# A product-key memory kernel: a second pair of chunks per unit summed by transfers, one bend on VectorE, the causal mask added on TensorE

### What does this kernel compute?

```
def _L0_ffn_ref(x, Wq_pk, pk_keys, Wq, keys_table, values_table, Wo):
    # 8 heads, 64 x 64 product keys, top 16 of 16 x 16 candidate sums
    def _pk(x, Wq_pk, pk_keys):
        q = (x @ Wq_pk).reshape(b, n, P, HEADS, DIM_KEY).transpose(2, 0, 1, 3, 4)
        sim = jnp.einsum('pbnhd,pkhd->pbnhk', q, pk_keys)
        scores, idx = jax.lax.top_k(sim, PK_TOPK)
        index = (idx[0][..., :, None] + (idx[1] * NUM_KEYS)[..., None, :]).reshape(...)
        score = (scores[0][..., :, None] + scores[1][..., None, :]).reshape(...)
        final_scores, pk_idx = jax.lax.top_k(score, FINAL_TOPK)
        return jax.nn.softmax(final_scores, axis=-1), jnp.take_along_axis(index, pk_idx, axis=-1)
    q = (x @ Wq).reshape(b, n, HEADS, DIM) * DIM ** (-0.5)
    kv_scores, indices = _pk(x, Wq_pk, pk_keys)
    k = jnp.einsum('bnhk,bnhkd->bnhd', kv_scores, keys_table[ind])
    v = jnp.einsum('bnhk,bnhkd->bnhd', kv_scores, values_table[ind])
    sim = jnp.where(causal, jnp.einsum('bihd,bjhd->bhij', q, k), neg)
    out = jnp.einsum('bhij,bjhd->bhid', jax.nn.softmax(sim, axis=-1), v)
    return out.transpose(0, 2, 1, 3).reshape(b, n, HEADS * DIM) @ Wo
```

### What does the change do?

A second pair, 13, is loaded and summed by transfers like the one at 10, which moves to 6; VectorE's ring has five buffers for its 14 pairs. The bend of pair 10 is done by VectorE. The causal mask is added in PSUM by a matmul with the identity, in place of an addition on VectorE. The copy of the transposed probabilities goes from ScalarE to VectorE. The transposed thresholds go to another half of the `side` buffer.

```diff
-RING = 6
+RING = 5
-D_MOVED = 10
+D_MOVED = (6, 13)
+D_BENT = 10
-J_RAW, J_SIMS, J_LOGITS, J_ROWS, J_PROBST, J_ATTEND = 1, 5, 8, 11, 18, 22
-A_RAW, A_Q, A_V, A_PROBS, A_ROWS_OUT, A_OVER, A_PROBST = 3, 4, 8, 9, 10, 10, 13
-V_ACC, V_LOGITS, V_DEN, V_Y = 5, 9, 15, 1
+J_RAW, J_SIMS, J_LOGITS, J_ROWS, J_PROBST, J_ATTEND = 1, 5, 8, 11, 18, 24
+A_RAW, A_Q, A_V, A_PROBS, A_ROWS_OUT, A_OVER = 3, 4, 8, 9, 10, 10
+V_ACC, V_LOGITS, V_PROBST, V_DEN, V_Y = 5, 9, 14, 15, 1
...
-        moved = sb("moved", [P, 2, BLK])
+        moved = [sb(f"moved{x}", [P, 2, BLK]) for x in range(len(D_MOVED))]
...
+        own = [d for d in range(PAIRED) if d not in D_MOVED]
         def sums(u, d):
-            return u * (PAIRED - 1) + d + 1 - (d >= D_MOVED)
+            return u * len(own) + sum(x <= d for x in own)
+        def bends(u, d):
+            return u * (PAIRED - 1) + d + (d < D_BENT)
         def buffer(u, d):
-            return moved if d == D_MOVED else weight[(sums(u, d) - 1) % RING]
+            return moved[D_MOVED.index(d)] if d in D_MOVED else weight[(sums(u, d) - 1) % RING]
...
                     load_a(u, 4)
                     load_a(u, 5)
-                    load_moved(u)
+                    load_moved(u, 0)
                     if u + 2 < UNITS:
                         store_scores(u + 2)
                     load_a(u, 6)
                     load_a(u, 7)
+                    load_moved(u, 1)
...
                 for u in range(UNITS + 1):
                     if u < UNITS:
                         pool.wait_ge(q["thr_added"], 16 * (u + 1))
-                        add_moved(u)
+                        for x in range(len(D_MOVED)):
+                            add_moved(u, x)
                     if u + 1 < UNITS:
                         add_thresholds(u + 1)
...
                     if n >= 2:
-                        pe.wait_ge(q["logits_ready"], n - 1)
+                        pe.wait_ge(q["v_ready"], n - 1)
...
-                    nc.tensor.transpose(side[0:2 * TILES, 0:P], pack[:].rearrange("p a t -> p (a t)"), ident[:]
+                    nc.tensor.transpose(side[0:2 * TILES, HALF:HALF + P], pack[:].rearrange("p a t -> p (a t)"), ident[:]
...
+                    mm(side[:, 0:HALF].rearrange("p (t k) -> p t k", t=TILES), ident_r[:],
+                       spread(causal[:], 1, TILES), start=True, stop=False)
                     for t in range(TILES):
                         at = [slice((2 * t + i) * SEQ, (2 * t + i + 1) * SEQ) for i in range(2)]
                         for i in range(2):
                             last = mm(side[half(i), t * SEQ:(t + 1) * SEQ],
-                                      qT[:, w % 2, at[i]], accS[0:D, at[i]], start=True, stop=True)
+                                      qT[:, w % 2, at[i]], accS[0:D, at[i]], start=False, stop=t == TILES - 1)
...
                 def exp_bent(k):
-                    act.wait_ge(q["bent"], k + 1)
                     u, d = divmod(k, PAIRED)
+                    if d == D_BENT:
+                        act.wait_ge(q["bent_dve"], u + 1)
+                    else:
+                        act.wait_ge(q["bent"], bends(u, d))
...
                     for d in range(PAIRED):
                         k = u * PAIRED + d
-                        bend(k)
+                        if d != D_BENT:
+                            bend(k)
                         if k > 0:
                             exp_bent(k - 1)
...
-                        if d == A_PROBST and u > 0:
-                            copy_probsT(u - 1)
...
+                def bend_here(u):
+                    w = buffer(u, D_BENT)
+                    dve.wait_ge(q["sum_dve"], sums(u, D_BENT))
+                    v_.scalar_tensor_tensor(w[:], w[:], STEEP, w[:], ALU.mult, ALU.min).then_inc(q["bent_dve"], 1)
...
                 def softmax_in(w):
                     dve.wait_ge(q["logits_ps"], w + 1)
                     logits = side[:, 0:HALF].rearrange("p (t k) -> p t k", t=TILES)
+                    s.did(v_.reduce_max(top1[:], logits, axis=AX))
+                    s.settle()
                     if w > 0:
                         dve.wait_ge(q["probsT_ps"], w)
-                    s.did(v_.tensor_tensor(probs[:], logits, spread(causal[:], 1, TILES), ALU.add))
-                    s.settle()
-                    s.did(v_.reduce_max(top1[:], probs[:], axis=AX))
-                    s.settle()
-                    v_.tensor_tensor(probs[:], probs[:], spread(top1[:], 2, SEQ), ALU.subtract
+                    v_.tensor_tensor(probs[:], logits, spread(top1[:], 2, SEQ), ALU.subtract
                                      ).then_inc(q["logits_ready"], 1)
+                def copy_probsT(w):
+                    dve.wait_ge(q["probsT_ps"], w + 1)
+                    if w > 0:
+                        dve.wait_ge(q["y_ps"], w)
+                    v_.tensor_copy(probsT[:], side[:].rearrange("p (a k) -> p a k", a=2)[:, :, 0:HALF // 2]
+                                   ).then_inc(q["probsT_ready"], 1)
...
-                        if d != D_MOVED:
+                        if d not in D_MOVED:
                             add_tiles(u, d)
+                        if d == D_BENT:
+                            bend_here(u)
...
+                        if d == V_PROBST and u > 0:
+                            copy_probsT(u - 1)
```

More of the change, by code:

```diff
@@ L521, in memory @@
         wq_all = sb("wq_all", [P, 2, HEADS * D], F32R)
-        causal = sb("causal", [P, SEQ])
+        causal = sb("causal", [P, SEQ], F32R)
+        ident_r = sb("ident_r", [P, P], F32R)
         acc = [core.ps(f"acc{i}", [P, BLK], scope) for i in range(2)]
@@ L530, in memory @@
             rows_ps rows_ready rows_out thr_added rden_in q_ps q_ready
-            sum_dve moved_in moved_sum bent w_ready w_used acc_scaled
+            sum_dve bent bent_dve w_ready w_used acc_scaled
             v_ps v_ready logits_ps logits_ready probs_ready probsT_ps probsT_ready
@@ L536, in memory @@
         b_in = [core.sem(f"b_in{j}") for j in range(B_TILES)]
+        moved_in = [core.sem(f"moved_in{x}") for x in range(len(D_MOVED))]
+        moved_sum = [core.sem(f"moved_sum{x}") for x in range(len(D_MOVED))]
         table_in = [core.sem(f"table_in{i}") for i in range(QUARTERS)]
@@ L583, in _ @@
                     split(nc, s, wq_all, wq_in[:])
+                    s.did(nc.vector.tensor_copy(ident_r[:], ident[:]))
                     dve.wait_ge(q["masks_made"], 1)
@@ L681, in load_b, with load_moved @@
                                  ).then_inc(b_in[j], 16)
-                def load_moved(u):
+                def load_moved(u, x):
                     if u > 0:
-                        sp.wait_ge(q["w_used"], (u - 1) * PAIRED + D_MOVED + 1)
+                        sp.wait_ge(q["w_used"], (u - 1) * PAIRED + D_MOVED[x] + 1)
                     for low in range(2):
-                        j = 2 * pair(D_MOVED)[1] + low
-                        sp.dma_start(moved[:, low], spread(sT_all[u % 3, j * B_ROWS:(j + 1) * B_ROWS, :], 1, A_ROWS)
-                                     ).then_inc(q["moved_in"], 16)
+                        j = 2 * pair(D_MOVED[x])[1] + low
+                        sp.dma_start(moved[x][:, low],
+                                     spread(sT_all[u % 3, j * B_ROWS:(j + 1) * B_ROWS, :], 1, A_ROWS)
+                                     ).then_inc(moved_in[x], 16)
                 def store_scores(v):
@@ L761, in _, with add_moved @@
                 add_thresholds(0)
-                def add_moved(u):
-                    i = pair(D_MOVED)[0]
-                    pool.wait_ge(q["moved_in"], 32 * (u + 1))
+                def add_moved(u, x):
+                    i = pair(D_MOVED[x])[0]
+                    pool.wait_ge(moved_in[x], 32 * (u + 1))
                     for low in range(2):
-                        pool.dma_start(moved[:, low],
+                        pool.dma_start(moved[x][:, low],
                                        spread(sT_all[u % 3, NK + i * A_ROWS:NK + (i + 1) * A_ROWS, :], 0, B_ROWS),
-                                       accum_op=ALU.add).then_inc(q["moved_sum"], 16)
+                                       accum_op=ALU.add).then_inc(moved_sum[x], 16)
                 for u in range(UNITS + 1):
@@ L949, in copy_rows @@
                         act.wait_ge(q["rows_out"], 16 * n)
-                    a.copy(tok_rows[:], side[0:2 * TILES, 0:P]).then_inc(q["rows_ready"], 1)
+                    a.copy(tok_rows[:], side[0:2 * TILES, HALF:HALF + P]).then_inc(q["rows_ready"], 1)
                 def copy_queries(v):
@@ L968, in exp_probs @@
                     a.activation(probs[:], probs[:], ACT.Exp).then_inc(q["probs_ready"], 1)
[L970 to L975, removed]
                 def bend(k):
                     u, d = divmod(k, PAIRED)
-                    if d == D_MOVED:
-                        act.wait_ge(q["moved_sum"], 32 * (u + 1))
+                    if d in D_MOVED:
```

(11 more changed lines are left out.)

### What does the profiler show before the change?

How to read it: one execution, slowest core, us unless ns; L and a number is a source line. 1 busy time by engine, 2 the same in 40 slices (tenths; PEclk the granted TensorE clock), 3 DMA queues, 4 the chain that set the end, 5 groups by cost and what they waited for, 6 DMA issues and landing times. The chain is left out here.

```text
span 5130.2 us, 62854 instructions
## 1 busy us (share of the span) xinstructions
PE 4577.6 (89%) x21253; PEld 2383.7 (46%) x21253; DVE 4471.6 (87%) x12293; ACT 4235.4 (83%) x2922; POOL 371.5 (7%) x352
## 2 busy tenths in 40 slices
PE   4469999999999999999999999999999998234998
PEld 3334444444444444444444444444444444234997
DVE  5589999999999999999999999999999995775776
ACT  2259999999999999999999999999999998112443
POOL 0000000000000000000000000000000000121011
PEclk9989999999999999999999999999999999556998
DMA  5256667666766666666667666766666664000000
GB/s 137 65 137 154 154 156 171 158 156 154 171 157 157 156 167 152 152 156 165 153 156 170 167 150 159 165 168 154 154 162 164 158 155 94 1 0 13 5 7 7
DMA packets 220820, 672.09 MB, mean 131 GB/s; under 512 B 24097, under 2 KB 58226, under 8 KB 219346
## 3 DMA queue, kind: packets, MB, share of 16 engines
q1 hardware_dynamic: 196946, 584.18, 44.9%
q0 software_dynamic: 23552, 83.90, 10.0%
HBM read 631.81 MB, written 69.74 MB: 137 GB/s over the span
## 5 line engine op out<-in xcount | busy, mean ns | idle before, releaser
L899 PE MATMUL acc<-weight,table 128*128 128x512 f32 x7680 | 3424.9, 600 | 22.4 <-ACT weight L991 22.4
L1038 DVE TENSOR_TENSOR weight<-tile_a,tile_b 128x2048 f32<-128x2048 f32 x960 | 2207.2, 2300 | 204.7 <-DMA tile_a<-sT_all 108.8
L899 PEld LDWEIGHTS acc<-weight,table 128*128 128x128 f32 x7680 | 1445.8, 192 | 1727.4 <-issue 1667.5
L984 ACT ACTIVATE weight<-weight 128x2048 f32<-128x2048 f32 x960 | 1823.5, 1900 | 47.3 <-DVE weight L1038 45.8
L991 ACT ACTIVATE weight<-weight 128x2048 f32<-128x2048 f32 x960 | 1820.4, 1896 | 0.0
L1638 ACT ACTIVATE hidden<-ps_h,b1e 128x512 f32<-128x512 f32 x256 | 169.0, 688 | 180.5 <-PE ps_h L1557 180.3
L1583 PEld LDWEIGHTS ps_e<-w,hidden 128*128 128x128 f32 x2048 | 269.1, 200 | 13.8 <-ACT hidden L1638 0.9
L1583 PE MATMUL ps_e<-w,hidden 128*128 128x64 f32 x2048 | 270.6, 281 | 0.4 <-ACT hidden L1638 0.4
L142 ACT ACTIVATE norm_std<-norm_sumsq,eps 128x8 f32<-128x8 f32 x40 | 12.0, 301 | 279.0 <-DVE norm_sumsq L139 278.8
L899 PE MATMUL acc<-moved,table 128*128 128x512 f32 x512 | 230.3, 592 | 0.2 <-ACT moved L991 0.2
L1051 DVE MATCH_REPLACE8 rest<-listed,sims 128x64 f32<-128x64 f32 x1024 | 207.5, 214 | 0.0
(11 more groups left out here) (208 smaller groups left out, 4047.8 us busy)
## 6 DMA issues: line engine op xcount, KB each, us to landing
tile_a<-sT_all SPq DMA_DIRECT2D x512, 512.0 KB, 7.9
tile_b<-sT_all SPq DMA_DIRECT2D x256, 512.0 KB, 8.5
moved<-sT_all SPq DMA_DIRECT2D x128, 512.0 KB, 7.7
moved<-sT_all POOLq DMA_DIRECT2D x128, 512.0 KB, 8.6
sT_all<-sT SPq DMA_DIRECT2D x64, 512.0 KB, 5.1
rdenB<-rows_all SPq DMA_DIRECT2D x64, 512.0 KB, 13.6
table_sorted<-in_table SPq DMA_DIRECT2D x16, 1024.0 KB, 11.3
table<-table_sorted SPq DMA_DIRECT2D x32, 512.0 KB, 6.3
```

Of the source, the lines that this page charges most:

```text
L899: last = mm(acc[u % 2][:, cc], table[:, jp, i, low, :], buffer(u, d)[:, low, cc], start=c == 0, stop=c == CHUNKS - 1)
L984: a.activation(buffer(u, d)[:], buffer(u, d)[:], ACT.Prelu, alpha=STEEP).then_inc(q["bent"], 1)
L1038: v_.tensor_tensor(weight[n % RING][:], spread(tile_a[i % A_RING][:], 1, 2), tile_b[:, 2 * jp:2 * jp + 2], ALU.add).then_inc(q["sum_dve"], 1)
```

### How long did it take before?

| | before |
|---|---|
| median of 3 executions (lowest to highest) | 5129.99 us (5116.79 to 5141.44) |
| profiled execution: time, span, granted clock | 5132.06 us, 5130.2 us, 0.95 |
| PE busy | 4577.6 us (89%) |
| DVE busy | 4471.6 us (87%) |
| ACT busy | 4235.4 us (83%) |
| POOL busy | 371.5 us (7%) |
| 2,000 to 2,247 us: PE, DVE, ACT busy | 241.22, 231.22, 240.08 us |
| the same stretch: granted clock, share of the transfer engines | 0.99, 0.67 |
| transfers, mean over the span | 131 GB/s |
| DVE sums L1038: 960, mean | 2,300 ns |
| ACT bends L984 and Exps L991: 960 each, mean | 1,900 and 1,896 ns |

### What was predicted before the run?

A loop of transfers and ACT work through pair 6 was to bound the unit: 49.2 plus 17.2 is 66.4 us, taken as 64.6, 1.4 above 63.2; times 64, 90 us more, so 5,220 us, range 5,055 to 5,340.

### Faster or slower?

The kernel now needs 7.9% more time.

| | before | changed |
|---|---|---|
| median (lowest to highest) | 5126.44 us (5116.79 to 5141.44), 6 executions | 5528.05 us (5524.38 to 5542.85), 6 executions |
| ratio | | 1.0787, 95% interval 1.0766 to 1.0807 |
| span and granted clock of the profiled execution | 5130.2 us, 0.95 | 5522.5 us, 0.93 |
| from one unit's bend of a given transferred pair to the next unit's, mean of 63 | 62.80 us (pair 10) | 68.86 us (pair 6) |

The change costs 402 us. The memory stage has 64 units, and 64 times the 6.06 us by which a unit grew in the profiled executions is 388 us, so nearly all of it lies there.

The account below looks back on a forecast made before the run.

Parts of the forecast that it names:

- the 1.8 us taken off the loop of dependences: Memory stage: B tiles issued earlier may take up to 3 us off the 66.4 us loop; 64.6 us was taken.
- the wait ahead of the transpose that it counted as gone: PE at the thresholds' transpose (L827): moved to columns without logits, it loses its wait, 1.6 us a unit.
- ScalarE must wait for pair 6: ACT's bend of pair 6: load at 2086.87, sum landed about 2105.1, but the old kernel bent pair 6 at 2101.37.
- A loop closes: Memory stage: rows copy to landed sum 49.2 us, then ACT from bend 6 to next rows copy 17.2, together 66.4 us.
- The mask matmul returns 0.37 us.: PE, per unit: adding the mask by matmul costs about 0.37 us, as four matmuls of that size took 1.50 us.
- TensorE alone would allow about 62.0 us a unit.: PE in the memory stage: 63.2 less 1.6 for the wait plus 0.4 for the mask, about 62.0 us a unit.
- The base unit is 63.2 us.: Memory stage before the change: 64 units in about 4,050 us, some 63.2 us each.
- The rival that the extra transfers slow the kernel by bandwidth: Follow-up forecasts, memory stage: the extra 2 MB of transfers per unit slow everything by contention, 5,500 us or more; no chance given.
- That the ring of five costs by itself: Follow-up forecast, DVE's ring: DVE waits over 2 us per unit for buffers, 5,200 us or more; no chance given.

### Why the prediction had the sign right and the size wrong

The forecast was 5,220 us, 90 us slower; measured were 5528.05 us, 402 us slower, outside the range. The steps that failed are the 1.8 us taken off the loop of dependences that it had added up, and the wait ahead of the transpose that it counted as gone.

The main cause is the pair of chunks summed by transfers at place 6, whose load stayed behind the sixth A tile. From the issue of the load to the pair's bend (ScalarE's Prelu on it) it takes 18.2 us, and ScalarE reaches that bend sooner. Put into the old kernel alone, place 6 for place 10 cost 319 us (5446.79 against 5127.33). With pair 9 in place of 6 the changed kernel took 5129.73 us (ratio to the kernel before 1.0002), and with pair 6 kept but its load issued ahead of A tile 4 it took 5067.94 us (ratio 0.9907).

Point by point:

- *ScalarE must wait for pair 6, since its sum lands about 18 us after its load goes out.* Right: from 2118.04 to 2136.27 it took 18.23 us, and ScalarE sat idle 397 us ahead of the transferred pairs over the run. In the old kernel it never waited for one.
- *A loop closes: rows copy, thresholds, A tiles, load, sum, bend, rows copy: 66.4 us.* Right: with the transpose later one round of it measured 66.95 us (66.4 us in the mean), and in the old kernel with pair 6 67.32 us, ScalarE having one bend more there. The prediction then took off 1.8 us ("B tiles issued earlier may take up to 3 us off") and used 64.6 us. That was the first step that failed, a guess that no row carried: A tiles to load measured 21.4 us with the transpose later, against 24.85 us in the old kernel, but rows copy to A tiles grew from 6.15 us to 9.1, so half a microsecond was gained, and the load to its bend took 1.0 us more (19.24 against 18.23). Without the guess the forecast would have been about 5,335 us (3.2 us more than its base on each of 64 units), within its range and still 193 us short.
- *PE's wait ahead of the transpose goes.* The second step that failed, and the larger one (the first is worth about 115 us, 1.8 us in 64 units; this one about 161). The transpose no longer waits for VectorE's subtraction but for ScalarE's copy of the values, and with ScalarE held up at pair 6 that wait is 3.7 us a unit over the run (4.06 us in the round that was read), where the forecast had taken off 1.6 us. The wait lies on a second, longer loop that the prediction did not see: VectorE's sum of pair 12, the load, bend 6, values copy, transpose, products of pairs 6 and 7, and by the ring of five again the sum of pair 12, 68.36 us. With the transpose four chunks later the kernel took 5366.79 us, 161 us less. In a kernel without the late pair the step holds in part: with the transpose alone moved to the other half of the buffer the old kernel gained 49 us, the wait falling from 12.8 to 7.8 us in 493 us.
- *The change of head* had no term. In seven of 63 rounds, where tables are loaded ahead of pair 6, the round was 76.32 us against 67.93 us in the others, 59 us in all; in the old kernel the same seven cost 5 us, with the transpose later 16 us, with the load of pair 6 issued early 12 us.
- *TensorE's clock* had no term. After the wait ahead of the transpose the granted clock fell to 0.57, and the eight matmuls of pair 6 took 6.30 us against 3.60 us. These 2.7 us lie inside the second loop. The old kernel had a little of this: after a wait of 3.56 us at the transpose the next 28 matmuls took 13.43 us, without a wait 12.18 us. The Trainium skill, in "TensorE: Matmul & The Clock Gate", Part 1: The HAM clock gate, describes two levels of TensorE's clock, 1.2 and 2.4 GHz, with the lower one granted after idleness; the trace agrees (0.57 after the wait, 1.00 from 2,086 us).
- *The mask matmul returns 0.37 us.* It took 0.79 us by its record, 0.72 us until the next matmul started. Of little weight here: in the changed kernel it stands 8 us ahead of the transpose, where TensorE then waits 4.06 us anyway.
- *TensorE alone would allow about 62.0 us a unit.* With the load of pair 6 issued early the unit is 61.95 us. The agreement is in part luck: two of the terms, the wait and the mask, came out otherwise (1.1 us of wait stayed on average, and the mask cost twice its price).
- *The base unit is 63.2 us.* The mean is 62.80 us; on 64 units the difference is 26 us, so the forecast would have been too low even by its own loop of 64.6 us.

Summed up: the unit grew by 6.06 us, from 62.80 to 68.86 us. By the kernel with the later transpose, 3.6 us of that are the loop that the prediction saw (66.4 us; it used 64.6), and 2.4 us are what the wait ahead of the transpose adds, the clock and the changes of head included.

The rival that the extra transfers slow the kernel by bandwidth is excluded by the kernel with pair 9: same bytes as in the changed kernel, same time as before the change, transfer engines 0.83 busy. That the ring of five costs by itself is excluded too: with pair 9, and with the load of pair 6 early, VectorE waits for a buffer 1.9 and 7.0 us in 493 us, where it waited 61.6. Its part in the second loop was not tested, as no kernel with a ring of six and two transferred pairs was run. That the second loop runs through the ring is read from the timeline, where the sum of pair 12 starts when pair 7 has been used, and from the fall of VectorE's wait for TensorE (61.6 to 26.5 us in 493 us) when the loop was shortened.

The rest of the change (second pair, one bend on VectorE, mask on TensorE, a copy on VectorE) brought nothing measurable on top in these runs: with pair 6 loaded in time the kernel is at 0.9907 of the time before, and the transpose moved alone is at 0.9909. Why pair 9 with the late load (ratio 1.0002) stays behind pair 6 with the early load (ratio 0.9907) is open; its trace shows more waiting of ScalarE for VectorE (22.8 against 10.6 us in 493 us) and of VectorE for tiles (18.5 against 8.6 us), and what starts those was not tested.

### What carries over to other kernels?

When a piece of work is handed to a chain of transfers, count back from its consumer: the chain's length from issue to landing must fit between the issue point and the consumer, and moving the consumer earlier means moving the issue as well. Where three engines are nearly full, follow each wait round until it comes back to itself; the longest such loop is the period, and a loop summed from rows should not be shortened by a guess. A wait that is exchanged for another one must be read again at the new producer's place in its own program, with the delays that the change adds there.

### What did the runs show of the hardware?

- A gap of about 4 us on TensorE was followed by about 6 us at a granted clock of 0.57; the eight matmuls after it took 6.30 us instead of 3.60, so this gap cost about 2.7 us more than itself. After a gap of 4.12 us in the kernel with the later transpose eight matmuls took 5.40 us, 1.8 us more.
- A 128x512 matmul, declared f32r, of the identity with a mask read with a repeated axis took 792 ns by its record, where the raw scores' four matmuls of the same size have a mean of 495 ns. Why was not tested.
- Sixteen transfer engines at a busy share of 0.83 and 188 GB/s (changed kernel with pair 9, 5129.73 us) went with the same time as 0.67 and 156 GB/s (kernel before, 5127.33 us).
- From the issue of a load of pair 6 (two transfers of 512 KB, then two adding ones) to the start of its bend it took 18.2 us, 19.2 us and, behind two loads of tables, 24.4 us, though one such transfer has a median of 6.2 to 8.2 us to landing.
